# Attention probabilities kept in fp32 through the transpose and the product with z, with two pieces of work moved to GpSimd

## The chip, the cores and the metric

The kernel runs on one core of a Trainium2 chip. The metric is device time in microseconds, from start to end of one launch. Two runs were timed: 361.16 and 361.94 us, median 361.55.

## The reference

Two layers with residuals work on x of shape (16, 32, 32, 32), in fp32. Normalisation `_gn` runs per sample and channel over the 32 x 32 places. Layer 0 is an attention over the 16 samples at each place, with 8 heads of 16 channels:

```python
zn = (z - mu) * rsqrt(var + EPS) * ln_w + ln_b          # layer norm over the 32 channels
q, k, v = zn @ Wq, zn @ Wk, zn @ Wv                     # 8 heads x 16
g = sigmoid(zn @ Wg + bg)
att = softmax(einsum('iabhc,jabhc->ijabh', q, k) / 4, axis=1)
o = einsum('ijabh,jabhc->iabhc', att, v) * g
x1 = x + o @ Wo + bo
# layer 1, on _gn(x1): gated projections a, b; k = einsum('bitc,bjtc->bijc', a, b); norm; gated output
```

## The kernel before, in words

The 1,024 places are taken in NS = 8 groups of 128 (four values of b by 32 of a), in periods j = 0 to 9. A "position" q is one b with four neighbouring a values: 32 positions per group, and a matrix of 64 columns (4 values by 16 samples) per position. Three groups are in work at once. In period j the kernel computes t = zn A (A is Wq times Wk per head, so q and k are never formed), the scores and the exponentials of group j; the softmax's norm of group m = j - 1; and for s = j - 2 the transposed probabilities, u = P zn, the product o = u Wv, the gate og, and the update of x1 in the tile xT. Layer norm runs one group ahead (j + 1). After period 9 comes layer 1, which this change leaves alone except for the sums of x1 that it starts from.

Each engine has its instructions in one fixed order, written by hand in `pe_period`, `dve_period`, `act_period`, `pool_period` and `sp_period`; semaphores tie them together, and an engine that waits holds back all that stands behind. There is no scheduler.

How P travels before: `dve_period` subtracts the maximum from the scores into S_sb (L896), ScalarE takes the exponential in place (L613), VectorE sums (L820) and inverts (L838), GpSimd multiplies (`pool_norm`, L427). Then P is split into two fp16 parts: ScalarE writes the high part into P2 (`p_high`, L601), GpSimd the low part (`p_low`, L433; VectorE does it in period 1). TensorE transposes one position at a time, high and low side by side, 128 columns in fp16 (`pe_PT`, L1194, 32 transposes a period). VectorE copies two of the four banks to PT (L850), ScalarE the other two (L623). `pe_u` makes two fp16 products per position (64 matmuls a period); Z holds zn in a block layout, also in high and low fp16, with each block written twice, so that 128 rows answer to P's high and low parts. ScalarE copies the eight banks of u to u_sb (L593). `pe_o` is 32 fp32 products on 32 x 32 tiles.

The layer norm of group j + 1: GpSimd scales x (`pool_ln_front`, L400, L404); VectorE sums and centres (`dve_ln_centre`, L805, L807); ScalarE squares (L557); VectorE makes the variance (`dve_ln_rstd`, L812, L815); GpSimd raises it to -1/2 and applies it and the weights (`pool_ln_back`, L410 to L416); ScalarE and GpSimd write the two fp16 parts to zn_tok (L567, L420). SyncE stores zn_tok to DRAM and loads it into Z in block form, eight DMAs.

The sums over x1 and x1 squared that layer 1's norm needs: GpSimd squares each group (`pool_sqx`, L440), VectorE reduces both (`dve_stats`, L826, L830).

The eight PSUM banks are shared: t and the gate use banks 0 to 2, the scores 3 and 4, the transposes 5 and 6, u banks 5, 3, 4, 6 in turn, o banks 3 to 6, and bank 7 serves znT and the output.

## Time and profile before

| | us |
|---|---|
| runs, median of 2 | 361.55 |
| the profiled execution | 361.4 |
| its span, first to last instruction | 359.5 |
| TensorE busy | 261.3 (73%) |
| VectorE busy | 259.8 (72%) |
| ScalarE busy | 218.0 (61%) |
| GpSimd busy | 195.9 (54%) |
| TensorE's mean granted clock | 0.937 of full |

The chain that ended last lies for 42% of the span on VectorE, for 39% on TensorE and for 9% on ScalarE. Start and weights take the first 36 us, the ten periods run to about 261 us, layer 1 takes the rest. In the rows below, "PE" is TensorE's matmuls, "PEld" its weight loads, "DVE" VectorE, "ACT" ScalarE, "POOL" GpSimd. A product in fp32 shows as two matmul records.

### The profile page before, as it was taken

The numbers are of one execution on the slowest core, as the hardware profiler recorded it, in microseconds if no ns is written. First come the engines' busy times: TensorE is split into PE (matmuls) and PEld (weight loads), VectorE is DVE, ScalarE is ACT, GpSimd is POOL, SyncE is SP. The second block draws the span as 40 slices with busy tenths as digits, with TensorE's granted clock in tenths as the row PEclk, the third lists the DMA queues.
The fourth block names the chain that finished last, engine by engine and source line by source line (L and its number), as shares of the span: only waits on it lengthen the run. The fifth ranks groups of instructions, "written<-read, shape, count | busy, mean of one in ns | idle before, by whom it ended". The sixth has DMA issues, their size and how long they took to land.

```text
span 359.5 us, 7455 instructions
## 1 busy us (share of the span) xinstructions
PE 261.3 (73%) x2982; PEld 154.9 (43%) x2982; DVE 259.8 (72%) x466; ACT 218.0 (61%) x392; POOL 195.9 (54%) x169
## 2 busy tenths in 40 slices
PE   0076865778788787797796797679628999998723
PEld 0065341673472462473463563456113445444223
DVE  4986789787879888978988858997876513401872
ACT  5535697487687597597596694675324643464601
POOL 6970762799859868958968433366316610000520
PEclk9999999789989999989999899999966999999968
DMA  7100131031220210310310321000000245344106
GB/s 246 23 0 29 31 85 36 2 86 33 65 56 0 76 46 3 89 31 0 89 33 9 82 60 31 0 3 2 2 1 0 58 109 127 118 119 118 58 0 233
DMA packets 34893, 19.66 MB, mean 55 GB/s; under 512 B 21228, under 2 KB 31788, under 8 KB 34860
## 3 DMA queue, kind: packets, MB, share of 16 engines
q1 hardware_dynamic: 34860, 19.20, 19.8%
q8 instruction: 23, 0.38, 0.4%
q14 instruction: 10, 0.08, 0.1%
HBM read 8.71 MB, written 6.29 MB: 42 GB/s over the span
## 4 chain that ended last, share of the span: by engine, by line
DVE 42%; PE 39%; ACT 9%; issue 7%; DMA 1%; DVEq 0%; POOL 0%
PE PS L1125 35%; DVE t_sb L876 6%; DVE nmax L892 5%; DVE S_sb L896 5%; DVE og L869 4%; DVE gn_part L964 3%; DVE sums L820 3%; DVE Z L1112 2%; DVE Z L1116 2%; ACT PP L623 2%; PE PS L1194 2%; PE PS L1389 1%; DVE rden L838 1%; DVE st L830 1%; DVE st L826 1%
## 5 line engine op out<-in xcount | busy, mean ns | idle before, releaser
L1125 PE MATMUL PS<-znT,A_bd 128*128 128x512 f16 x192 | 46.8, 385 | 11.6 <-DVE t_sb L876 10.3
L427 POOL TENSOR_TENSOR S_sb<-S_sb,rden 128x512 f32<-128x512 f32 x32 | 35.5, 1131 | 28.1 <-DVE rden L838 28.1
L876 DVE TENSOR_TENSOR t_sb<-PS,t_sb 128x512 f16<-128x512 f32 x64 | 41.1, 682 | 7.3 <-ACT t_sb L607 6.9
L607 ACT CAST t_sb<-PS 128x512 f16<-128x512 f32 x64 | 36.6, 608 | 15.1 <-PE PS L1125 13.7
L613 ACT ACTIVATE S_sb<-S_sb 128x512 f32<-128x512 f32 x32 | 20.2, 631 | 32.0 <-DVE S_sb L896 32.0
L433 POOL TENSOR_TENSOR PP<-S_sb,PP 128x512 f16<-128x512 f32 x28 | 31.8, 1158 | 11.2 <-ACT PP L601 11.2
L1125 PE MATMUL PS<-zbd,t_sb 128*128 128x64 f16 x768 | 27.7, 196 | 13.2 <-DVE t_sb L876 12.4
L1125 PE MATMUL PS<-PP,Z 128*128 128x128 f16 x512 | 35.4, 238 | 0.2 <-DVE PP L850 0.2
L1125 PEld LDWEIGHTS PS<-zbd,t_sb 128*128 128x128 f16 x768 | 24.9, 100 | 24.3 <-DVE t_sb L876 16.7
L1125 PEld LDWEIGHTS PS<-PP,Z 128*128 128x128 f16 x512 | 34.6, 121 | 1.0 <-issue 0.6
L593 ACT COPY u_sb<-PS 128x512 f32<-128x512 f32 x64 | 33.8, 621 | 1.7 <-PE PS L1125 1.6
L410 POOL TENSOR_TENSOR ln_rs<-ln_ve,minus_half 128x16 f32<-128x16 f32 x7 | 20.4, 2914 | 25.0 <-DVE ln_ve L815 25.0
L1125 PEld LDWEIGHTS PS<-znT,A_bd 128*128 128x128 f16 x192 | 16.7, 98 | 40.1 <-DVE t_sb L876 24.1
L1082 DVE SCALAR_TENSOR_TENSOR u_sb<-S_sb,PS 128x128 f32<-128x128 f32 x64 | 15.8, 290 | 24.3 <-ACT S_sb L755 24.2
L1125 PE MATMUL PS<-W_bd,t_sb 128*128 128x512 f16 x96 | 28.0, 403 | 4.2 <-ACT t_sb L744 4.2
L892 DVE TENSOR_REDUCE nmax<-PS 128x32 f32<-128x512 f32 x32 | 21.5, 671 | 8.5 <-PE PS L1125 8.5
L896 DVE TENSOR_TENSOR S_sb<-PS,nmax 128x512 f32<-128x512 f32 x32 | 22.1, 692 | 3.4 <-DVE nmax L892 0.5
L549 POOL TENSOR_TENSOR col<-col,minus_half 128x1 f32<-128x1 f32 x1 | 0.6, 559 | 43.1 <-DVE col L1099 43.1
L1194 PE MATMUL PS<-ident,PP 128*128 128x128 f16 x256 | 20.2, 233 | 4.5 <-DVE PP L850 2.8
L820 DVE TENSOR_REDUCE sums<-S_sb 128x32 f32<-128x512 f32 x32 | 21.7, 677 | 0.5 <-ACT S_sb L613 0.4
L1194 PEld LDWEIGHTS PS<-ident,PP 128*128 128x128 f16 x256 | 16.2, 104 | 12.3 <-issue 11.7
L869 DVE SCALAR_TENSOR_TENSOR og<-th,PS 128x512 f32<-128x512 f32 x32 | 19.8, 679 | 2.0 <-PE PS L1125 1.9
(198 smaller groups left out, 568.0 us busy)
## 6 DMA issues: line engine op xcount, KB each, us to landing
Z<-zn_dram SPq DMA_DIRECT2D x64, 64.0 KB, 2.9
x_tok<-in_x SPq DMA_DIRECT2D x4, 512.0 KB, 5.6
zn_dram<-zn_tok SPq DMA_DIRECT2D x8, 256.0 KB, 2.0
zbd<-znT SPq DMA_DIRECT2D x32, 64.0 KB, 2.0
k_dram<-og SPq DMA_DIRECT2D x4, 512.0 KB, 3.2
th<-k_dram SPq DMA_DIRECT2D x16, 128.0 KB, 2.8
out_x<-u_sb SPq DMA_DIRECT2D x4, 512.0 KB, 3.7
PP<-u_sb SPq DMA_DIRECT2D x8, 128.0 KB, 2.4
```

What stands on the lines that cost most here:

```text
L410: nc.gpsimd.tensor_tensor(ln_rs[:, par], ln_ve[:, par], minus_half[:, 0:A2 * SB], ALU.pow).then_inc(ln_z, 1)
L427: nc.gpsimd.tensor_tensor(P, P, bcast(rden[:, 32 * k:32 * k + 32], 2, N), ALU.mult).then_inc(p_nrm, 1)
L433: ops.tensor_tensor(P2[:, 8 * k:8 * k + 8, LO], P, P2[:, 8 * k:8 * k + 8, HI], ALU.subtract).then_inc(p_lo, 1)
L593: nc.scalar.copy(u_sb[:, :, 4 * k:4 * k + 4].rearrange("p h q i -> p q h i"), bank_u(k)[:, :].rearrange("p (q h i) -> p q h i", q=4, h=H)) ...
L607: nc.scalar.copy(t_sb[:, HI, :, h], bank_tg(h)[:, :].rearrange("p (q i) -> p q i", i=N)).then_inc(t_hi, 1)
L820: nc.vector.tensor_reduce(sums[:, 32 * k:32 * k + 32], S_sb[:, 8 * k:8 * k + 8] .rearrange("p q a n -> p (q a) n"), op=ALU.add, axis=AX.X) ...
L869: nc.vector.scalar_tensor_tensor(out=og[:, k], in0=th[:, par, k], scalar=1.0, in1=bank_o(k)[:, :], op0=ALU.add, op1=ALU.mult).then_inc(o_o ...
L876: nc.vector.tensor_tensor(t_sb[:, LO, :, h], bank_tg(h)[:, :].rearrange("p (q i) -> p q i", i=N), t_sb[:, HI, :, h], ALU.subtract).then_in ...
L892: nc.vector.tensor_reduce(nmax[:, k % 2], S, op=ALU.max, axis=AX.X).then_inc(s_max, 1)
L896: nc.vector.tensor_tensor(S_sb[:, 8 * k:8 * k + 8].rearrange("p q a n -> p (q a) n"), S, bcast(nmax[:, k % 2], 2, N), ALU.subtract).then_i ...
L1125: return nc.tensor.matmul(o, l, r, start=start, stop=stop)
L1194: last = nc.tensor.transpose(bank_b(k)[:, :].bitcast(f16)[:, 128 * (q % 8):128 * (q % 8) + 128], P2[:, q].rearrange("p k m -> p (k m)"), i ...
```

## The change

P stays in fp32. S_sb is double-buffered, `p_high` and `p_low` are gone, and TensorE transposes S_sb itself, two positions (128 columns) at a time: 16 fp32 transposes a period. ScalarE makes all four copies to PT. Z holds zn in fp32 once, one position of each pair in rows 0 to 63 and the other in rows 64 to 127; u is one fp32 product per position, 64 rows deep, in two row tiles that write different banks, in four groups of eight. SyncE stores the fp32 zc (two DMAs), not zn_tok. The centring of the layer norm goes to GpSimd (`pool_ln_centre`), with VectorE only scaling the sum; VectorE's variance moves from ahead of t to behind its third residual. GpSimd adds x1 and its square into two accumulators (`acc`), and VectorE reduces these once, in period 9.

```diff
@@ pool_ln_centre, new; p_low, gone
+        def pool_ln_centre(pool, j, par):
+            zf = zc[:, par].rearrange("p e b d -> p (e b) d")
+            pool.wait_ge(ln_v, LV * j + 2)
+            nc.gpsimd.tensor_tensor(zf, zf, bcast(ln_mu[:, par], 2, D), ALU.add).then_inc(ln_z, 1)
...
@@ pool_sqx
+            pool.wait_ge(x1_sq, 3 * s)
             nc.gpsimd.tensor_tensor(sqx[:, :], v, v, ALU.mult).then_inc(x1_sq, 1)
+            nc.gpsimd.tensor_tensor(acc[:, 0], acc[:, 0], v, ALU.add).then_inc(x1_sq, 1)
+            pool.wait_ge(x1_sq, 3 * s + 2)
+            nc.gpsimd.tensor_tensor(acc[:, 1], acc[:, 1], sqx[:, :], ALU.add).then_inc(x1_sq, 1)
@@ sp_store, sp_period
+            for r in range(2):
+                sp.dma_start(zn_dram[j, r].rearrange("e n f m -> (n f) e m"),
+                             zc[r::2, par].rearrange("p e b d -> p e (b d)")).then_inc(zn_st[par], 16)
...
-            else:
+            if j >= 2:
                 sp.wait_ge(u_mm, 8 * (j - 1))
@@ act_period
             if B:
+                PT_copy(0)
                 PT_copy(1)
             if A and not early:
                 act_znT(act, j)
             if B:
+                PT_copy(2)
                 PT_copy(3)
-                u_copies(range(4))
+                u_copies(range(8))
             if LN and not early:
                 act_ln_square(act, j + 1, 1 - par)
-            if B:
-                u_copies(range(4, 8))
@@ dve_ln_centre
+            if j == 0:
+                nc.vector.scalar_tensor_tensor(out=z, in0=bcast(ln_mu[:, par], 2, D), scalar=-1.0 / D, in1=z,
+                                               op0=ALU.mult, op1=ALU.add).then_inc(ln_v, 1)
+            else:
+                nc.vector.tensor_scalar(ln_mu[:, par], ln_mu[:, par], -1.0 / D, None, ALU.mult).then_inc(ln_v, 1)
@@ dve_period
-            if stats:
-                dve_stats(dve, s - 1)
...
                 if h == 3 and B:
+                    if LN:
+                        dve_ln_rstd(dve, j + 1, 1 - par)
                     gate_o(range(A2))
@@ pe_PT
-                pe.wait_ge(p_lo, 4 * s + k + 1)
+                pe.wait_ge(p_nrm, 4 * s + k + 1)
                 if k >= 2:
-                    pe.wait_ge(pt_ok[k % 2], 2 * s + 1)
-                for q in range(8 * k, 8 * k + 8):
-                    last = nc.tensor.transpose(bank_b(k)[:, :].bitcast(f16)[:, 128 * (q % 8):128 * (q % 8) + 128],
-                                               P2[:, q].rearrange("p k m -> p (k m)"), ident16[:, :])
+                    pe.wait_ge(pt_ok, 4 * s + k - 1)
+                for i in range(4):
+                    q = 8 * k + 2 * i
+                    last = nc.tensor.transpose(bank_b(k)[:, 128 * i:128 * i + 128],
+                                               S_sb[:, s % 2, q:q + 2].rearrange("p q a n -> p (q a n)"), ident[:, :])
@@ pe_u
-                    mm(o, Zq[:, HI], PT[:, q], True, False)
-                    last = mm(o, Zq[:, LO], PT[:, q], False, True)
-                last.then_inc(u_mm, 1)
+            pe.wait_ge(s_sub, 4 * min(s + 2, NS))
+            for g in range(4):
+                if g < 2:
+                    pe.wait_ge(pt_ok, 4 * s + 3 + g)
+                else:
+                    pe.wait_ge(u_ok, 8 * s + 2 * g - 2)
+                for i in range(4):
+                    for r in range(2):
+                        rows = slice(64 * r, 64 * r + 64)
+                        last = mm(bank_u(2 * g + r)[:, 128 * i:128 * i + 128], Z[rows, par, 4 * i + g],
+                                  PT[rows, 4 * g + i])
+                        if i == 3:
+                            last.then_inc(u_mm, 1)
```

What stands in a row on ScalarE at the beginning of a period, before (the copies to PP are those of PT, then znT, u, the square, t):

```order
L623 COPY PP<-PS 128x1024
L575 COPY znT<-PS 128x1024
L623 COPY PP<-PS 128x1024
L593 COPY u_sb<-PS 128x4x8x16 x4
L557 ACTIVATE sq<-zc 128x512
L593 COPY u_sb<-PS 128x4x8x16 x4
L607 CAST t_sb<-PS 128x32x16 x3
```

and now:

```order
L627 COPY PP<-PS 128x512 x2
L586 COPY znT<-PS 128x1024
L627 COPY PP<-PS 128x512 x2
L605 COPY u_sb<-PS 128x4x8x16 x8
L568 ACTIVATE sq<-zc 128x512
L611 CAST t_sb<-PS 128x32x16 x8
L578 CAST zn_tok<-zc 128x512
L617 ACTIVATE S_sb<-S_sb 128x512
```

There are four copies to PT in place of two, the square stands behind the last copy of u, and the eight casts of t follow each other with the cast of zn_tok behind them, ahead of the first exponential.

On VectorE, from the beginning of a period to the fifth residual of t, before:

```order
L850 COPY PP<-PS 128x1024
L820 TENSOR_REDUCE sums<-S_sb 128x32
L850 COPY PP<-PS 128x1024
L820 TENSOR_REDUCE sums<-S_sb 128x32
L838 RECIPROCAL rden<-sums 128x64
L805 TENSOR_REDUCE ln_mu<-zc 128x16
L807 SCALAR_TENSOR_TENSOR zc<-ln_mu,zc 128x512
L812 TENSOR_REDUCE ln_var<-sq 128x16
L815 TENSOR_SCALAR ln_ve<-ln_var 128x16
L826 TENSOR_REDUCE st<-xT 128x16
L830 TENSOR_REDUCE st<-sqx 128x16
L876 TENSOR_TENSOR t_sb<-PS,t_sb 128x32x16 x3
```

and now:

```order
L818 TENSOR_REDUCE sums<-S_sb 128x32 x2
L833 RECIPROCAL rden<-sums 128x64
L800 TENSOR_REDUCE ln_mu<-zc 128x16
L806 TENSOR_SCALAR ln_mu<-ln_mu 128x16
L864 TENSOR_TENSOR t_sb<-PS,t_sb 128x32x16 x3
L810 TENSOR_REDUCE ln_var<-sq 128x16
L813 TENSOR_SCALAR ln_ve<-ln_var 128x16
L855 SCALAR_TENSOR_TENSOR og<-th,PS 128x512 x4
L864 TENSOR_TENSOR t_sb<-PS,t_sb 128x32x16 x5
```

The copies, the centring and the sums over x1 are gone, and the variance has moved to directly ahead of og.

## Rows read from the trace of the kernel before

**Rows 1.** Two periods: length, busy PE, PEld, DVE, ACT, POOL (count), clock, DMA, GB/s.
```profile
152.74:179.20 26.46, 21.42 (x312) 13.80 (x309) 22.38 (x37) 19.61 (x35) 20.52 (x17) 0.94 0.16 41
179.20:204.30 25.10, 19.66 (x304) 11.87 (x301) 21.82 (x36) 18.78 (x34) 17.56 (x14) 1.00 0.17 44
```

**Rows 2.** Chain of waits, in that period's front: start us, us, what.
```profile
180.10 0.91 ACT znT L575
...
183.88 0.54 ACT sq L557
...
184.44 0.70 DVE ln_var L812
...
186.26 0.96 DVE st L830
```

**Rows 3.** Timeline of that period: start us, us, engine, line, what [idle before].
```profile
177.87 0.74 DVE L905 SCALAR_TENSOR_TENSOR xT<-PS,bo_col,xT 128x512 f32<-128x512 f32 x1
...
180.84 3.73 PE L1125 MATMUL PS<-PP,Z 128*128 128x128 f16 x64
...
181.79 2.08 ACT L593 COPY u_sb<-PS 128x512 f32<-128x512 f32 x4
...
185.16 0.18 DVE L815 TENSOR_SCALAR ln_ve<-ln_var 128x16 f32<-128x16 f32 x1
...
186.14 1.67 ACT L607 CAST t_sb<-PS 128x512 f16<-128x512 f32 x3
...
186.45 2.35 PE L1125 MATMUL PS<-u_sb,Wv_p 32*32 32x512 f32 x64
...
188.94 2.46 DVE L869 SCALAR_TENSOR_TENSOR og<-th,PS 128x512 f32<-128x512 f32 x4
...
190.88 1.26 POOL L416 TENSOR_TENSOR zc<-zc,b_bc 128x512 f32<-128x512 f32 x1
...
197.36 0.63 ACT L613 ACTIVATE S_sb<-S_sb 128x512 f32<-128x512 f32 x1 [1.72 <-DVE S_sb L896]
...
203.50 0.74 DVE L905 SCALAR_TENSOR_TENSOR xT<-PS,bo_col,xT 128x512 f32<-128x512 f32 x1
```

**Rows 4.** The period before it: timeline, and last a window with the granted clock.
```profile
151.41 0.74 DVE L905 SCALAR_TENSOR_TENSOR xT<-PS,bo_col,xT 128x512 f32<-128x512 f32 x1
...
154.59 4.84 PE L1125 MATMUL PS<-PP,Z 128*128 128x128 f16 x64
...
163.64 2.48 DVE L869 SCALAR_TENSOR_TENSOR og<-th,PS 128x512 f32<-128x512 f32 x4 [0.24 <-PE PS L1125]
...
153.50:155.00 1.50, 1.22 (x13) 1.25 (x13) 1.42 (x3) 1.22 (x3) 0.00 (x0) 0.50 0.00 0
```

**Rows 5.** TensorE: fp32 transposes (then min/median/max ns), gate, its loads, layer 1's fp32 products.
```profile
352.20 0.49 PE L1389 MATMUL PS<-ident,Z 128*128 128x128 f32 x3
...
L1389 PE MATMUL PS<-ident,Z x32: 272/293/448, 348.4 to 353.4; 128*128 128x128 f32 x32
...
196.44 0.82 PE L1125 MATMUL PS<-znT,Wg_s 32*128 32x512 f16 x6
...
196.43 0.11 PEld L1125 LDWEIGHTS PS<-znT,Wg_s 32*128 32x128 f16 x4
...
L1125 PE MATMUL PS<-PP,u_sb 128*32 128x128 f32 x128 | 11.8, 553 | 0.0
```

**Rows 6.** Chain of waits in period 1.
```profile
56.90 1.56 DVE PP L433 x2
```

**Rows 7.** Timeline of periods 8 and 9: the gated product.
```profile
241.57 2.48 DVE L869 SCALAR_TENSOR_TENSOR og<-th,PS 128x512 f32<-128x512 f32 x4
...
256.27 2.48 DVE L869 SCALAR_TENSOR_TENSOR og<-th,PS 128x512 f32<-128x512 f32 x4
```

**Rows 8.** Groups by line: busy us, mean ns, idle before.
```profile
L850 DVE COPY PP<-PS 128x1024 f16<-128x1024 f16 x16 | 11.0, 687 | 2.8 <-PE PS L1194 2.8
...
L807 DVE SCALAR_TENSOR_TENSOR zc<-ln_mu,zc 128x512 f32<-128x512 f32 x8 | 8.2, 1028 | 0.3
```

More of the change, by code:

```diff
@@ L255, in build @@
         out_st = sem("out_st")
-        LZ, LV = 7, 4
+        LZ, LV = 8, 4
         LOOPS = (NS - 4) // 2
@@ L275, in wait_zn @@
             if j == 0:
-                engine.wait_ge(ln_0, LZ)
+                engine.wait_ge(ln_0, 7)
             else:
@@ L300, in sp_period @@
                 sp_store(sp, j + 1, 1 - par)
-            else:
+            if j >= 2:
                 sp.wait_ge(u_mm, 8 * (j - 1))
-            sp.wait_ge(zn_st[par], 16 * (half + 1))
-            for copy in range(2):
+            sp.wait_ge(zn_st[par], 32 * (half + 1))
+            for r in range(2):
                 for e in range(A2):
-                    r0 = 64 * copy + N * e
-                    sp.dma_start(Z[r0:r0 + N, par, :, :, e].rearrange("p f k d b -> p f k (d b)"),
-                                 zn_dram[:, :, bass.ds(j, 1), :, e].rearrange("n f s k m -> n (f s) k m")
+                    r0 = 64 * r + N * e
+                    sp.dma_start(Z[r0:r0 + N, par, :, D * e:D * e + D],
+                                 zn_dram[j, r, e].rearrange("n f (b d) -> n (f b) d", b=SB)
                                  ).then_inc(Z_ld[par], 16)
@@ L446, in pool_period @@
                 pool_norm(pool, j - 1, (0, 1))
-            if stats:
+                pool_norm(pool, j - 1, (2, 3))
+            if LN and not (j == 0):
+                pool_ln_centre(pool, j + 1, 1 - par)
+            if j >= 3:
                 pool_sqx(pool, j - 3)
-            if tail:
-                pool_norm(pool, j - 1, (2, 3))
             if LN:
                 pool_ln_back(pool, j + 1, 1 - par)
-            own = tail and not (j == 1)
-            if own:
-                p_low(pool, nc.gpsimd, j - 1, (0, 1))
             if LN:
                 pool_ln_low(pool, j + 1, 1 - par)
-            if own:
-                p_low(pool, nc.gpsimd, j - 1, (2, 3))
         def z1_norm(engine, ops, g, done):
@@ L521, in _ @@
             nc.gpsimd.memset(zbd[:, :, :, :].rearrange("p e k c -> p (e k c)").bitcast(f32), 0.0).then_inc(zeros_z, 1)
-            for k in range(2):
-                nc.gpsimd.memset(Z[:, k].rearrange("p f k e d b -> p (f k e d b)").bitcast(f32), 0.0).then_inc(zeros_z, 1)
+            nc.gpsimd.memset(Zmem[:, 0:4096], 0.0).then_inc(zeros_z, 1)
             pool.wait_ge(gn_ok, 9)
@@ L526, in _ @@
             pool_ln_front(pool, 1, 1)
+            pool_ln_centre(pool, 1, 1)
             pool_clear2()
             for j in range(3):
-                pool_period(pool, j, j % 2, tail=j >= 1, stats=False)
+                pool_period(pool, j, j % 2, tail=j >= 1)
             for it in range(LOOPS):
@@ L622, in PT_copy @@
                 act.wait_ge(pt_mm, 4 * s + k + 1)
-                nc.scalar.copy(PT[:, 8 * k:8 * k + 8].rearrange("p q m -> p (q m)"),
-                               bank_b(k)[:, :].bitcast(f16)).then_inc(pt_ok[1], 1)
+                nc.scalar.copy(PT[:, 4 * k:4 * k + 4].rearrange("p m x -> p (m x)"),
+                               bank_b(k)[:, :]).then_inc(pt_ok, 1)
             if B:
+                PT_copy(0)
                 PT_copy(1)
@@ L644, in act_period @@
                 else:
-                    t_high((0, 1, 2))
-                    p_high((0, 1))
-                    t_high((3, 4))
-                    p_high((2, 3))
+                    t_high(range(6))
                     act_ln_square(act, 2, 0)
-                    t_high((5, 6, 7))
+                    t_high((6, 7))
                 exps((0,))
@@ L661, in act_period @@
             if A:
-                t_high((0, 1, 2))
-            if tail:
-                p_high((0, 1, 2) if A else range(4))
-            if A:
-                t_high(range(3, H))
+                t_high(range(H))
             if LN:
                 act_ln_high(act, j + 1, 1 - par, half + par)
-            if tail and A:
-                p_high((3,))
             if A:
@@ L843, in dve_gate_weights, with dve_period @@
                                     ALU.subtract).then_inc(wprep, 1)
-        def dve_period(dve, j, par, tail=True, B=True, A=True, LN=True, stats=True):
+        def dve_period(dve, j, par, tail=True, B=True, A=True, LN=True):
             s, m = j - 2, j - 1
-            for i, k in enumerate((0, 2)):
-                if B:
-                    dve.wait_ge(pt_mm, 4 * s + k + 1)
-                    nc.vector.tensor_copy(PT[:, 8 * k:8 * k + 8].rearrange("p q m -> p (q m)"),
-                                          bank_b(k)[:, :].bitcast(f16)).then_inc(pt_ok[0], 1)
-                if tail:
-                    dve_sums(dve, m, (2 + i,))
             if tail:
+                dve_sums(dve, m, (2, 3))
                 dve_reciprocal(dve, m, 1)
@@ L1027, in _ @@
             for j in range(3):
-                dve_period(dve, j, j % 2, tail=j >= 1, B=j >= 2, stats=False)
+                dve_period(dve, j, j % 2, tail=j >= 1, B=j >= 2)
             for it in range(LOOPS):
```

139 lines of the change are left out of this document (61 added, 78 removed).

## The prediction

> **What bounds the kernel now.** The windows by stage come first, then the chain of waits, then the timeline of one whole period. The kernel has eight like periods; in the second of the two shown [rows 1] TensorE is busy 19.66 us of 25.10, VectorE 21.82, ScalarE 18.78 and GpSimd 17.56. So no engine is idle enough to be ignored, and VectorE is the fullest. The changed kernel takes from VectorE, per period, two copies of 0.69 (mean 687 ns [rows 8]), two sums over x1, 0.96 each at most [rows 2], and a centring of 1.03 [rows 8], for which a small scaling comes: 4.1 us less. The question is whether the end of a period follows from that.
>
> I split a period at one event, the x1 update on VectorE. It ends at 177.87 + 0.74 = 178.61 and next at 204.24 [rows 3]: 25.63 us. In between there is a second mark, the start of the gated product og at 188.94, 10.33 us after the first mark. I call what lies before og the front and what lies behind it the tail (15.3 us). The tail is VectorE's string: four og, five residuals of t, then maxima, subtractions and sums. The change removes none of these, and none of them waits for what it does remove. So all that it can win or lose in a period lies in the front. There the chain of waits names ScalarE first (the copy of znT, four copies of u, the square), then VectorE (ln_var, the sums over x1), then og [rows 2, 3]. TensorE is no looser: its product u starts at 180.84, the product o follows at 186.45 for 2.35 us and ends at 188.80, just before og starts [rows 3]. Both strings end together, which means that taking 4.1 us from VectorE alone buys nothing here; it only shows how late TensorE and ScalarE are.
>
> Some periods have a spell at the lower clock. The period before that one is such a case, with a mean granted clock of 0.94 against 1.00 [rows 1]. There u takes 4.84 us in place of 3.73; in the stretch around its start the granted clock was 0.50 (1.2 GHz), and TensorE had been waiting for part of the time ahead of it; og starts at 163.64, 11.49 us after the x1 update that ended at 152.15 [rows 4]. Such a spell costs 1.1 to 1.2 us a period.
>
> **The front, step by step (times from the x1 update).**
>
> *Transposes.* 32 in fp16 become 16 in fp32. Three fp32 transposes took 0.49 us at the full clock and one alone 272 ns [rows 5], so they follow each other by 0.11: 16 are 1.8 us, about what 32 in fp16 took. Nothing.
>
> *Their copies.* VectorE made two and ScalarE two; now ScalarE makes all four, at 0.52 each (four fp32 copies of one bank took 2.08 [rows 3]). ScalarE comes free at 0.59, when the last tanh is done. Copies 0 and 1 end at 1.63, znT (0.91 [rows 2]) at 2.54, copy 2 at 3.06, copy 3 at 3.58. The first product u waits for copy 2, since it takes over its bank. It starts at 3.1 instead of 2.23: **0.9 us late**.
>
> *The products u.* 64 in fp16 took 3.73 us. Now there are 32 in fp32, each two matmul records, in two row tiles. The dearest end is a row of fp32 products with 128 columns moved: 64 records in 5.9 us (11.8 for 128 [rows 5]). But there one record lasts 553 ns, against 272 of a transpose of the same length, since operands are read with gaps, and here both are contiguous. The cheapest end is 32 records' worth of 0.107: 3.4 us, if two row tiles stream at once. Six matmuls of 512 columns on two row tiles took 0.82 us [rows 5]; each engine tile did three of 213 ns plus 0.17 of latency, so both streamed at once, and four weight loads there lay inside 0.11 us. That row is the nearest (row tiles, 128 wide), so I take 3.4, **0.85 for each of four groups**, and keep 5.9 and fully serial 6.8 (64 by 0.107) for the range.
>
> The groups cannot run through: group 2 waits for two copies of u, group 3 for four. With 0.2 us of latency the copies run from 4.15 to 6.23 (four), 6.25 to 7.29 (two), 7.35 to 8.4 (two), where before all eight ended at 7.7. The square (0.54) ends at 8.95, three casts of t (1.67 [rows 3]) at 10.6, VectorE's third residual at 11.3.
>
> *The variance* is now taken behind that residual, directly ahead of og: 0.70 [rows 2] + 0.17 us that stood in ScalarE's shadow. og starts at 12.1 to 12.4. TensorE on its own would allow it at 11.7: u ends at 7.2, three t in 2.1, o in 2.35. So **+1.9 us** for each period with a layer norm (j = 2 to 6), at either clock: 9.5. For j = 7, which has none, og waits for TensorE alone: +0.6 at the full clock, +1.7 if the lower clock falls on u; I take +1.0.
>
> *In the tail,* ScalarE's narrow copy of zn now stands ahead of the first exponential and waits for GpSimd. From the end of the variance GpSimd needs 6.8 us (185.16 + 0.18 to 190.88 + 1.26 [rows 3]), so it ends near 12.3 + 6.9 = 19.2 and ScalarE's cast of 1.0 at 20.2. The exponential, 197.36 before, is due at 18.75 + 1.9 = 20.7. It is hidden by 0.5 us. If it were not, the exponential has some more room, since VectorE first does a second subtraction. GpSimd itself loses four subtractions and gains a centring and two adds of 1.05 to 1.27 us; it waits anyway for VectorE. The SyncE queue issues one store more, and its loads of Z wait for u of the same period, long past; Z is read two periods later. Nothing.
>
> **Start and end.** In j = 0 the centring on GpSimd stands ahead of 1.4 us of memsets, which moves its layer norm, ScalarE's cast and the gate weights by +0.5. In j = 1 VectorE loses two pairs of subtractions, 1.56 us for the first [rows 6], and a centring; the gain is between 0 and 3.8 (2 x 1.56 + 0.7), and since the square then waits for GpSimd's centring and the last casts for the square, I take -1.3. In j = 8 VectorE sets og at 241.57 [rows 7] behind its weights; it loses 3.3 us, but the eight copies of u and o permit about 240.8: -0.7. In j = 9 og comes 0.9 earlier than 256.27 [rows 7], then a pair of sums stands between og and the x1 update, +0.9: 0.
>
> **The sum:** 9.5 + 1.0 + 0.5 - 1.3 - 0.7 = +9.0. The profiled execution took 361.4 us (span 359.5, 1.9 around it), 0.15 below the median of 361.55. So 361.4 + 9.0 = 370.4, and I say **370.5 us**. A measurement here tells 2% (7.2 us: under 354.3, over 368.8) from no change.
>
> **The rivals.**
>
> *A second load waits for the first matmul of its tile (or the tiles take turns).* An fp32 product is two records on one tile, so if the second's weight load can't start before the first has streamed, each record costs 0.107 + 0.107 and u takes 6.8 us. Against 3.4 that moves o by 3.3 us, less 1.1 that ScalarE hides: +2.2 in six periods, +3 in the last two, and each group is exposed at the lower clock too: 370.5 + 13 + 6 = 390. Against it: the four loads inside 0.11 us go to two tiles, two to each. 10%. The Trainium skill, "TensorE: Matmul & The Clock Gate", section "The mechanism" (row/col tiling), states that a weight load overlaps matmuls in flight only if its row group differs. By that rule this case would be the sum; the row of the four loads speaks against it.
>
> *The delay is taken in, and the clock stays up.* The lower clock came in about five of eight stretches of this kind (one is shown [rows 4]). If denser fp32 work keeps TensorE at 2.4 GHz in all of them, 5 x 1.1 comes back: 365, no measurable change. For it: TensorE waits less ahead of u. Against it: it now waits between groups. 22%.
>
> *Faster: VectorE was the bound.* If ScalarE is ready earlier than I lay out (copies 0 and 1 ahead of the last tanh's end can't be, but the groups' waits can vanish) and the clock stays up, og is set by TensorE's own work: 0.6 + 1.8 + 3.4 + 2.1 + 2.35 = 10.0. That is 0.3 under now in a period at full clock, 1.4 in one with a spell: 2 x 0.3 + 4 x 1.4 = 6.2, with 1.3 of j = 1 and 2 of the last two, less 0.5: 352.4. It decides at one place: the first u no later than 2.5 us after the x1 update. ScalarE's order puts znT ahead of copy 2, which speaks plainly against it. 7%.
>
> *GpSimd late.* If its operations stretch by a fifth beside VectorE, ScalarE's cast reaches past the exponential by 0.9 and takes VectorE's sums along: 5 x 1 on top, 375.5. 6%.
>
> **How the numbers follow.** My forecast has 55% and by itself spans 365 to 376 (1.1 to 2.7 a period, start and end within 1.5). The range 362 to 380 holds it, the second and the fourth rival (83%), and leaves out 352 and 390. Slower: 40 of the forecast's 55, the 10 and the 6, some of the second's (2): 58%. Same: 35%. Faster: 7%.
>
> **What would show it.** In the profile after: the first u about 3.1 us behind the x1 update with ScalarE's copy as releaser; u in four pieces over some 4 us with 64 records; og 12.1 to 12.4 behind the update, released by ln_ve or o; period 27.5 us; the tail still 15.3. Wrong would be: u in one piece over 6 us or more (first rival), a clock of 1.0 in all front stretches (second), a tail shorter than 15 us (then I misread what the tail waits for), or ScalarE waiting for GpSimd at its cast (fourth).

## The result, and the profile after

The changed kernel takes 368.44 us in the median of 11 runs (367.26 to 372.53), the kernel before 360.08 (358.66 to 361.94, 10 runs). The ratio is 1.026, with an interval of 1.0215 to 1.0304: slower, by 8.4 us between the medians. Medians are over all executions of a kernel, ratios over those in the faster of its two states alone, so the two need not divide out. The profiled execution took 372.5 us at a mean clock of 0.925, with a span of 370.3 where before had 359.5; seven others took 367.3 to 368.4 us at a mean clock of 0.943 to 0.961.

| busy us | before | after |
|---|---|---|
| TensorE | 261.3 | 263.6 |
| VectorE | 259.8 | 239.4 |
| ScalarE | 218.0 | 203.2 |
| GpSimd | 195.9 | 181.0 |

Three engines have 15 to 20 us less to do, and the kernel is slower. The timeline of the period that answers to [rows 3] says where (start us, us, engine, line, what, in brackets the idle time before it and what ended it):

```profile
183.48 0.74 DVE L894 SCALAR_TENSOR_TENSOR xT<-PS,bo_col,xT 128x512 f32<-128x512 f32 x1
...
184.70 1.06 ACT L627 COPY PP<-PS 128x512 f32<-128x512 f32 x2
...
185.64 1.03 ACT L586 COPY znT<-PS 128x1024 f16<-128x1024 f16 x1
...
186.54 1.10 ACT L627 COPY PP<-PS 128x512 f32<-128x512 f32 x2
...
187.31 2.06 PE L1115 MATMUL PS<-PP,Zmem 64*128 64x128 f32 x32 [0.77 <-ACT PP L627]
...
189.60 2.14 PE L1115 MATMUL PS<-PP,Zmem 64*128 64x128 f32 x32 [0.23 <-ACT u_sb L605]
...
190.79 2.05 ACT L605 COPY u_sb<-PS 128x512 f32<-128x512 f32 x4 [0.27 <-PE PS L1115]
...
192.73 0.64 ACT L568 ACTIVATE sq<-zc 128x512 f32<-128x512 f32 x1
...
193.72 2.35 PE L1115 MATMUL PS<-u_sb,Wv_p 32*32 32x512 f32 x64
193.88 1.89 DVE L864 TENSOR_TENSOR t_sb<-PS,t_sb 128x512 f16<-128x512 f32 x3 [6.72 <-ACT t_sb L611]
...
195.68 0.68 DVE L810 TENSOR_REDUCE ln_var<-sq 128x16 f32<-128x512 f32 x1
...
196.39 0.17 DVE L813 TENSOR_SCALAR ln_ve<-ln_var 128x16 f32<-128x16 f32 x1
196.48 1.88 DVE L855 SCALAR_TENSOR_TENSOR og<-th,PS 128x512 f32<-128x512 f32 x3
...
203.41 1.08 ACT L578 CAST zn_tok<-zc 128x512 f16<-128x512 f32 x1 [1.70 <-POOL zc L427]
...
204.92 0.63 ACT L617 ACTIVATE S_sb<-S_sb 128x512 f32<-128x512 f32 x1 [0.43 <-DVE S_sb L885]
```

The x1 update ends at 184.22. The first u starts 3.09 us behind it, u comes in two pieces of 32 records with a wait of 0.23 between them, VectorE idles 6.72 us until the first casts of t are there, and og starts at 196.48, 12.26 us behind the update against 10.33 in [rows 3]. Of these 1.93 us, 0.86 are the later start of u, and 0.70 its length (4.43 us from its start to its end, where it was 3.73). The o that follows ends 0.41 ahead of og; before, it ended 0.14 ahead. The chain of waits of this stretch, by line, reads:

```profile
by line: ACT u_sb L605 25.0%; PE PS L1115 19.3%; DVE t_sb L864 15.2%; ACT PP L627 11.8%; ACT znT L586 7.4%; ACT S_sb L617 5.1%; DVE ln_var L810 4.9%; ACT th L622 4.7%; ACT sq L568 4.2%; ACT t_sb L611 3.9%; issue 2.9%; DVE og L855 0.4%; DVE 
```

ScalarE's pieces sum to 62% of it. VectorE's freed time is idle time now. From the end of one x1 update to the end of the next it is 27.22 us, where it was 25.63 in [rows 3]. In the window by engines, the period is at the full clock (length, busy PE, PEld, DVE, ACT, POOL, clock, DMA, GB/s):

```profile
183.50:211.44 27.94, 20.62 (x292) 12.48 (x292) 19.36 (x34) 18.28 (x33) 17.29 (x14) 1.00 0.15 31
```

The ends of the x1 updates cut the difference of the two profiled executions into parts (measured: the x1 updates start at 99.45, 229.62 and 259.89 before, at 101.81, 237.50 and 270.81 after):

| | predicted | measured |
|---|---|---|
| up to the end of j = 2 | 0.5 - 1.3 + 1.9 = +1.1 | +2.4 |
| j = 3 to 7 | 4 x 1.9 + 1.0 = +8.6 | +5.5 |
| j = 8 and 9 | -0.7 | +3.0 |
| behind | 0 | -0.1 |
| sum | +9.0 | +10.8 |

One new thing stands in j = 9. VectorE casts the biases of layer 2 there, while GpSimd clears two buffers:

```profile
256.88 8.14 DVE L930 CAST b_s<-b_r 128x128 bf16<-128x128 f32 x1
...
256.78 1.27 POOL L452 TENSOR_TENSOR acc<-acc,sqx 128x512 f32<-128x512 f32 x1
...
257.98 3.51 POOL L543 MEMSET x_tok<- 128x4096 f32 x1
...
261.43 3.51 POOL L545 MEMSET PP<- 128x4096 f32 x1
...
265.38 0.23 DVE L930 CAST b_s<-b_r 128x128 bf16<-128x128 f32 x1
...
266.59 2.48 DVE L855 SCALAR_TENSOR_TENSOR og<-th,PS 128x512 f32<-128x512 f32 x4
```

A cast of 0.23 us took 8.14: it began beside GpSimd's last add and ended when both memsets were over. og stands behind it, 12.25 us after the x1 update, against 10.34 before [rows 7].

### The profile page after: what moved, and what is told of

Its sections match the earlier page's. It is cut to its first block, busy times and chain, and to the rows that moved or that the text cites. A ratio compares the mean times of both kernels' runs of the same rounds, so it can differ in the third digit from the quotient of the medians.

```text
span 370.3 us, 7135 instructions
## 1 busy us (share of the span) xinstructions
PE 263.6 (71%) x2854; PEld 152.6 (41%) x2854; DVE 239.4 (65%) x434; ACT 203.2 (55%) x376; POOL 181.0 (49%) x160
## 4 chain that ended last, share of the span: by engine, by line
DVE 40%; PE 36%; ACT 16%; issue 5%; DMA 1%; POOL 0%; DVEq 0%
PE PS L1115 32%; DVE t_sb L864 7%; ACT u_sb L605 5%; DVE nmax L881 5%; DVE S_sb L885 4%; DVE og L855 4%; DVE gn_part L953 3%; DVE sums L818 3%; DVE b_s L930 3%; ACT PP L627 2%; ACT t_sb L611 2%; DVE Zmem L1102 2%; DVE Zmem L1106 2%; PE PS L1380 1%; ACT S_sb L617 1%
## 5 line engine op out<-in xcount | busy, mean ns | idle before, releaser
L1115 PE MATMUL PS<-znT,A_bd 128*128 128x512 f16 x192 | 47.0, 387 | 11.1 <-DVE t_sb L864 10.8
L438 POOL TENSOR_TENSOR S_sb<-S_sb,rden 128x512 f32<-128x512 f32 x32 | 33.1, 1058 | 40.5 <-DVE rden L833 40.5
L1115 PE MATMUL PS<-PP,Zmem 64*128 64x128 f32 x512 | 34.8, 287 | 6.1 <-ACT PP L627 4.1
L1115 PE MATMUL PS<-zbd,t_sb 128*128 128x64 f16 x768 | 28.9, 200 | 13.6 <-DVE t_sb L864 12.8
L605 ACT COPY u_sb<-PS 128x512 f32<-128x512 f32 x64 | 32.9, 595 | 9.3 <-PE PS L1115 9.3
L1115 PEld LDWEIGHTS PS<-zbd,t_sb 128*128 128x128 f16 x768 | 26.1, 102 | 24.7 <-DVE t_sb L864 16.7
L1115 PEld LDWEIGHTS PS<-PP,Zmem 64*128 64x128 f32 x512 | 31.9, 194 | 9.6 <-issue 6.0
L881 DVE TENSOR_REDUCE nmax<-PS 128x32 f32<-128x512 f32 x32 | 21.5, 673 | 10.8 <-PE PS L1115 10.8
L1185 PE MATMUL PS<-ident,S_sb 128*128 128x128 f32 x128 | 19.3, 298 | 5.5 <-ACT PP L627 5.5
L627 ACT COPY PP<-PS 128x512 f32<-128x512 f32 x32 | 17.4, 597 | 8.2 <-PE PS L1185 8.2
L622 ACT ACTIVATE th<-PS,bg_h 128x512 f32<-128x512 f32 x32 | 20.7, 678 | 1.7 <-PE PS L1115 1.7
```

What stands on the lines that cost most here:

```text
L438: nc.gpsimd.tensor_tensor(P, P, bcast(rden[:, 32 * k:32 * k + 32], 2, N), ALU.mult).then_inc(p_nrm, 1)
L605: nc.scalar.copy(u_sb[:, :, q:q + 7:2].rearrange("p h q i -> p q h i"), bank_u(k)[:, :].rearrange("p (q h i) -> p q h i", q=4, h=H)).then_ ...
L622: nc.scalar.activation(th[:, par, k], bank_tg(H + k)[:, :], ACT.Tanh, bias=bg_h[:, :], scale=0.5).then_inc(g_th, 1)
L627: nc.scalar.copy(PT[:, 4 * k:4 * k + 4].rearrange("p m x -> p (m x)"), bank_b(k)[:, :]).then_inc(pt_ok, 1)
L881: nc.vector.tensor_reduce(nmax[:, k % 2], S, op=ALU.max, axis=AX.X).then_inc(s_max, 1)
L1115: return nc.tensor.matmul(o, l, r, start=start, stop=stop)
```

## The experiments

All times are medians; ratios are to the kernel before on the same chip. Its medians were 359.83 us beside the first four, 359.92 beside the second four and 360.11 beside the last four. "Front" is the time from the end of the x1 update to the start of og, as in the prediction.

**1. Two copies of P^T back on VectorE.**

```
@@ act_period
-                PT_copy(0)
                 PT_copy(1)
...
-                PT_copy(2)
                 PT_copy(3)
@@ dve_period
+            for i, k in enumerate((0, 2)):
+                if B:
+                    dve.wait_ge(pt_mm, 4 * s + k + 1)
+                    nc.vector.tensor_copy(PT[:, 4 * k:4 * k + 4] ..., bank_b(k)[:, :]).then_inc(pt_ok[0], 1)
```

> The changed kernel, with two of the four copies to PT given back to VectorE. Theory (ScalarE's string sets the front): ScalarE loses 1.06 us ahead of u, the first u starts about 2.3 us behind the x1 update in place of 3.09, og about 11.4 to 11.6 in place of 12.26, the tail stays 14.97. That is 0.7 to 0.9 us in each of six periods and up to 1 in j = 8: 5 to 6 us faster than the changed kernel, about 363. Rival (VectorE was and is the bound, the copies on it cost what they take): 1.3 us more per period, about 376.

Measured: 366.28 us, ratio 1.0217 (1.0168 to 1.0266); the profiled span is 363.0. That is 2.2 us off the changed kernel's median, where I had expected 5 to 6, and the two intervals overlap; the gain is read from the trace at its place. The first u starts at 2.25 instead of 3.09, and og 11.42 behind the update in each of four periods instead of 12.26:

```profile
178.10 0.74 DVE L898 SCALAR_TENSOR_TENSOR xT<-PS,bo_col,xT 128x512 f32<-128x512 f32 x1
...
181.09 2.06 PE L1119 MATMUL PS<-PP,Zmem 64*128 64x128 f32 x32 [0.42 <-DVE PP L843]
...
187.50 2.35 PE L1119 MATMUL PS<-u_sb,Wv_p 32*32 32x512 f32 x64
...
190.26 2.48 DVE L859 SCALAR_TENSOR_TENSOR og<-th,PS 128x512 f32<-128x512 f32 x4
```

So 0.84 us of the front came from the copies that went to ScalarE, and it passes to og undiminished: from the update of j = 2 to that of j = 7 the trace is 4.2 us shorter (131.50 against 135.69), five times 0.84. TensorE's o ends at 189.85; the last 0.4 us before og are the variance.

**2. The variance ahead of the residuals.** The square goes ahead of the last two copies of u.

```
-                u_copies(range(8))
+                u_copies(range(6))
...
+            if B:
+                u_copies((6, 7))
@@ dve_period
                 dve_ln_centre(dve, j + 1, 1 - par)
+                dve_ln_rstd(dve, j + 1, 1 - par)
```

> The changed kernel, with ScalarE's square put behind the sixth copy of u and VectorE's variance ahead of the residuals of t, as before the change. Theory: VectorE waits 6.7 us ahead of its first residual, so the variance is free there, and og then waits for the product o alone: 11.85 behind the x1 update in place of 12.26, 0.4 us in each of five periods, 2 us in all; GpSimd's layer norm ends earlier too. Rival (the variance stands on the path by its full 0.87 us): 0.87 x 5 = 4.4 us.

Measured: 369.80 us, ratio 1.0284 (1.0219 to 1.0348): no gain over the changed kernel. In the one full period whose front was at the full clock, the front was 11.84, 0.42 less. In the others it was 12.4 to 12.6, with TensorE at the lower clock for a part of each, which in the changed kernel it was in none of them. One of them:

```profile
181.50:195.00 13.50, 11.50 (x153) 8.17 (x153) 6.74 (x12) 10.24 (x19) 10.26 (x9) 0.87 0.09 21
```

Eight fp32 transposes took 1.85 us there, 1.12 in the changed kernel. So the variance costs 0.4 at the full clock, and in this execution the gain is lost to spells at the lower clock, of the kind that the kernel before has [rows 4]. That the spells came because of the edit is not shown: experiment 12 has the variance in the same place and none of them in its full periods.

**3. GpSimd's memsets wait for the weights of layer 2.**

```
+            pool.wait_ge(wprep2, 37)
             nc.gpsimd.memset(bbd[1].rearrange("p n j c -> p (n j c)"), 0.0).then_inc(bbd_z, 1)
```

> The changed kernel, with GpSimd's two memsets of 4,096 fp32 columns (3.5 us each) held back until VectorE has finished the bias pieces of period 9. Theory: the casts on VectorE stand still while GpSimd writes these memsets (8.14 us for two that take 0.23 each when nothing is beside them). Without them og of period 9 starts when the product o is done, near 264.2 in place of 266.59: 2.3 us faster, about 366. Rival (the casts are slow for a reason of their own, or the memsets held back now delay layer 1): no gain, or a loss of up to 3 us.

Measured: 369.63 us, ratio 1.030 (1.0252 to 1.0348). In the trace the repair works: the cast that took 8.14 takes 1.25, still beside an add of GpSimd, the one behind it 0.23. og of j = 9 starts 9.90 behind the update and waits for TensorE, and the fronts of the full periods are 12.26 as in the changed kernel:

```profile
255.78 1.25 DVE L931 CAST b_s<-b_r 128x128 bf16<-128x128 f32 x1
...
257.39 0.23 DVE L931 CAST b_s<-b_r 128x128 bf16<-128x128 f32 x1
...
258.62 3.51 POOL L544 MEMSET x_tok<- 128x4096 f32 x1 [1.68 <-DVE B L940]
...
263.14 2.48 DVE L856 SCALAR_TENSOR_TENSOR og<-th,PS 128x512 f32<-128x512 f32 x4 [4.58 <-PE PS L1116]
```

The profiled span fell by 4.0 us, but the median of the runs shows nothing of it. I take the 2.35 us in j = 9 from the trace alone; that the whole kernel got faster by it is not shown.

**4. The sums over x1 back on VectorE.**

```
@@ dve_period
+            if j >= 3:
+                dve_stats(dve, s - 1)
@@ pool_sqx
-            nc.gpsimd.tensor_tensor(acc[:, 0], acc[:, 0], v, ALU.add).then_inc(x1_sq, 1)
...
-            nc.gpsimd.tensor_tensor(acc[:, 1], acc[:, 1], sqx[:, :], ALU.add).then_inc(x1_sq, 1)
```

> The changed kernel, with the sums over x1 back on VectorE, one pair in each period as before the change (GpSimd squares only). Theory (VectorE waits in the front, 6.7 us): the 1.9 us are free in every period, the tail is unchanged; only period 9 changes, where the two sums over the accumulators no longer stand between og and the x1 update but a pair stands ahead of the bias pieces: within 1 us of the changed kernel. Rival (VectorE's load sets the period): 1.9 us more in five to six periods, about 10 us slower, 378.

Measured: 366.41 us, ratio 1.0233 (1.0165 to 1.0301). The fronts of the full periods stay at 12.26: VectorE takes 2 us of sums back for nothing. The fronts of j = 8 and 9 fall to 10.52 and 10.50, from 11.74 and 12.25. In j = 9 the sums delay the casts until the first memset is over; the copies of B behind them then take 4.30 us beside the second.

**5. The row tiles one after the other.** All matmuls of row tile 0 of a bank pair, then all of tile 1; the work is the same.

```
-                for i in range(4):
-                    for r in range(2):
+                for r in range(2):
+                    for i in range(4):
```

> The fp32 product u is issued with all eight matmuls of the first row tile of a bank ahead of the eight of the second, in place of alternating between the two tiles; nothing else changes. My theory: the 57 ns per record of the changed kernel comes from two row tiles that run beside each other, so without the alternation a record takes about 107 ns; a half of u takes about 3.4 us instead of 2.06, u ends about 2.7 us later, the front grows from 12.26 to about 14.5 and the run by 15 to 22 us (385 to 392). Rival: a 64-row fp32 product simply costs 57 ns in any order (its 32 columns are short); then the halves stay at 2.06 to 2.14 us, the front at 12.26, and the time within 2 us of the changed kernel.

Measured: one run of 375.76 us. The 64 records of u come in one piece:

```profile
188.63 5.17 PE L1115 MATMUL PS<-PP,Zmem 64*128 64x128 f32 x64 [0.77 <-ACT PP L627]
```

That is 81 ns for a record, between the 64 of an alternated half (2.06 / 32) and the 107 to 112 by which the records of one tile follow each other within its run. My number (3.4 us a half) was wrong: a run of eight records on one tile still overlaps in part with the run on the other. u ends 0.74 us later (5.17 us in place of 4.43, the wait between the halves gone), but og had stood 0.41 behind o for the variance, so the front grows by 0.32 only. What it does tell: alternation is worth 0.7 us a period in u, and the time of u in the changed kernel is that of two tiles that stream side by side.

**6. Four repairs together.** Experiments 1 and 3, the variance ahead of the residuals with the square behind the copies, and every second copy of u on VectorE.

```
-                u_copies(range(8))
+                u_copies((0, 2, 4, 6))
@@ dve_period, behind the scaling of the mean
+                for k in (1, 3, 5, 7):
+                    dve.wait_ge(u_mm, 8 * s + k + 1)
+                    nc.vector.tensor_copy(u_sb[...], bank_u(k)[...]).then_inc(u_ok[1], 1)
```

> The changed kernel with four repairs together: copies 0 and 2 of P^T back on VectorE, copies 1, 3, 5, 7 of u on VectorE, the variance of the next norm ahead of the residuals on VectorE, GpSimd's memsets held back until the layer-2 weights are cast. My theory, from the trace with the P^T copies alone repaired (front 11.42: second half of u waits 0.24, og waits 0.41 behind the variance): front about 10.8, period about 25.8, j = 9 repaired by 2.3; about 358.5 us, that is no change against the kernel before (ratio 0.993 to 1.003). Rival 1: what the change removed from VectorE shows now that nothing else holds the front; front 10.1 or less, 352 us, ratio 0.98. Rival 2: VectorE, given back the copies, is late for the residuals or the variance; front 11.4 or more, over 362 us.

Measured: 366.40 us, ratio 1.0243 (1.0193 to 1.0293). The theory missed by 8 us; the second rival is right. VectorE comes to u behind its sums, its reciprocal and its mean, so TensorE's second half waits 0.89 instead of 0.23. And a second thing appears:

```profile
186.04 1.28 DVE L856 COPY u_sb<-PS 128x512 f32<-128x512 f32 x2
...
186.86 2.06 PE L1126 MATMUL PS<-PP,Zmem 64*128 64x128 f32 x32 [0.89 <-DVE u_sb L856]
...
190.43 1.28 POOL L452 TENSOR_TENSOR acc<-acc,sqx 128x512 f32<-128x512 f32 x1
...
190.79 0.95 DVE L812 TENSOR_SCALAR ln_ve<-ln_var 128x16 f32<-128x16 f32 x1
```

An operation of 16 columns, 0.17 us in the changed kernel, took 0.95 and ended with GpSimd's add. Fronts of the full periods: 11.56 to 11.78.

**7. The kernel before without the sums over x1** in the looped periods.

```
-            if stats:
+            if stats and j in (NS, NS + 1):
                 dve_stats(dve, s - 1)
```

> The kernel before with VectorE's sums over x1 and its squares left out in the periods where the loop runs over the first layer's positions (the sums are then of three positions only): it takes off VectorE's queue, and off nothing else, 2.1 us a period, more than the change took off in all. My theory: VectorE's freed time was not on the path that sets the front; fronts stay at 10.33 at full clock, time within 1 us of the kernel before (ratio 0.997 to 1.001). Rival: VectorE was what set the pace, then 1 us or more in each of five periods goes, 354 us, ratio 0.985.

Measured: 359.05 us, ratio 1.0019 (0.9981 to 1.0057). The fronts at the full clock are 10.17 and 10.18, from 10.33. Work of 2 us a period, taken from the fullest engine, moves og by 0.15. VectorE's load was not what set the front of these periods. The front of j = 8, where the sums are still made, is 13.04 at the full clock, from 11.21: VectorE's weight pieces for layer 2, which set og there, now lie beside all four of GpSimd's low parts, where before they had begun ahead of them and were nearly done:

```profile
232.90 4.54 POOL L433 TENSOR_TENSOR PP<-S_sb,PP 128x512 f16<-128x512 f32 x4 [2.36 <-ACT PP L601]
...
235.29 2.22 DVE L926 TENSOR_TENSOR W_bd<-w_f,W_bd 32x64 f16<-32x64 f32 x2
```

Two such pieces take 0.35 us when nothing is beside them.

**8. The kernel before with the memsets waiting**, as in experiment 3.

> The kernel before with GpSimd's two memsets held back until VectorE has cast the second layer's weights, as done before for the changed kernel (where og of j = 9 came 2.3 us earlier). My theory: before, the casts that lie beside the memsets are hidden behind TensorE's front (og of j = 9 at 10.33), so nothing is gained: within 0.7 us of the kernel before (ratio 0.998 to 1.002), and the copies of B take 0.91 us instead of 4.19. Rival: the stretched copies hold back the variance or og before as well, then 1 to 3 us faster.

Measured: 358.69 us, ratio 1.0003 (0.9972 to 1.0035). The copies of B take 0.92 us in place of 4.19, and og of j = 9 starts 9.38 behind the update in place of 10.34:

```profile
250.43 0.92 DVE L951 COPY B<-b_s 1x512 bf16<-1x512 bf16 x3
...
254.19 2.48 DVE L870 SCALAR_TENSOR_TENSOR og<-th,PS 128x512 f32<-128x512 f32 x4 [2.85 <-PE PS L1126]
```

So the memsets delayed og by 1 us in the kernel before too, which I had not expected; one microsecond is below what the runs can tell.

**9. Only the GpSimd part of the change, on the kernel before.**

```
-            if stats:
-                pool_sqx(pool, j - 3)
             if tail:
                 pool_norm(pool, j - 1, (2, 3))
+            if LN and not (j == 0):
+                pool_ln_centre(pool, j + 1, 1 - par)
+            if j >= 3:
+                pool_sqx(pool, j - 3)
```

and `pool_sqx`, `dve_ln_centre` and `dve_stats` as in the change.

> The kernel before (P in two fp16 parts, u in fp16) with only the GpSimd part of the change: the centring of the next norm and the sums of x1 on GpSimd. My theory: GpSimd, which before still makes P's low parts, becomes late: 1.05 of centring and 1.27 twice of sums go ahead of the variance's power, and the squares of x1 move behind the second pair of normalizations, so the low parts come about 3.7 us later, subtractions 2 and 3 of the scores wait for them and the tail grows by 1.5 to 3 us in each of six full periods: 369 to 378, ratio 1.025 to 1.05. Rival 1: GpSimd has the room (it idled ahead of the power), only the casts beside the memsets in j = 9 cost as they do in the changed kernel: 359 to 362. Rival 2: VectorE's freed 2.6 us a period were worth something: under 356.

Measured: 373.28 us, ratio 1.0344 (1.0301 to 1.0387). The size is as expected, the place is not, so the theory falls. The tail is 14.96 us, against 14.97 in the changed kernel, and j = 3 to 7 together are only 0.5 us longer than before (102.98 to 233.68, against 99.45 to 229.62). Of the span's 12.1 us more, 8.7 lie in j = 8 and 9 (fronts 15.65 and 12.88), and 3.5 ahead of the end of j = 2. The front of four full periods is 11.42:

```profile
189.37 0.63 ACT L577 ACTIVATE sq<-zc 128x512 f32<-128x512 f32 x1 [1.21 <-POOL zc L410]
...
191.99 2.35 PE L1147 MATMUL PS<-u_sb,Wv_p 32*32 32x512 f32 x64 [1.18 <-ACT u_sb L613]
...
243.40 4.56 POOL L439 TENSOR_TENSOR PP<-S_sb,PP 128x512 f16<-128x512 f32 x4
244.52 1.17 DVE L941 CAST Wgo_bd<-w_f 32x32 f16<-32x32 f32 x1
...
246.87 1.13 DVE L941 CAST Wgo_bd<-w_f 32x32 f16<-32x32 f32 x1
...
250.07 1.28 DVE L887 SCALAR_TENSOR_TENSOR og<-th,PS 128x512 f32<-128x512 f32 x2
```

In the full periods the square, which stands ahead of ScalarE's last four copies of u, waits 1.21 us for GpSimd's centring, and TensorE's o waits for those copies. In j = 8 VectorE's weight casts of 0.17 us take 1.1 to 1.3 beside GpSimd's adds and subtractions, and og is behind them.

**10. Only the P part of the change.** The changed kernel with `pool_sqx`, `dve_ln_centre` and `dve_stats` of before, and no centring on GpSimd.

> The changed kernel with the centring and the sums of x1 back on VectorE as before: only P in fp32, its transposes, u in row tiles and all four P^T copies on ScalarE are left of the change. My theory: the loss belongs to ScalarE's copies, which stand ahead of u, and stays: front 11.9 to 12.3 in the full periods; the variance comes ahead of og, so up to 0.4 us a period may come back, and the casts of j = 9 no longer stall on the memsets (about 2 us back, as with the sums on VectorE); 364 to 367, ratio 1.012 to 1.02. Rival: the GpSimd part was half of the loss or more; then 360 to 363.

Measured: 365.87 us, ratio 1.015 (1.011 to 1.0191). Fronts of the full periods 12.26 and 12.27, as in the changed kernel; 10.52 and 10.50 in j = 8 and 9.

**11. Copies of P^T split, memsets waiting** (experiments 1 and 3 together).

> The changed kernel with P^T copies 0 and 2 back on VectorE and GpSimd's memsets held back until the layer-2 weights are cast; the copies of u stay on ScalarE. My theory, by the two runs with one of these each: front 11.42 in the full periods, no waits for u copies but 0.24, j = 9 at 9.9 to 10.4 in place of 12.26; span about 361 and time about 363 (ratio 1.005 to 1.012), faster than the combined version, whose u copies on VectorE came late behind VectorE's sums. Rival: as in the runs with one repair, TensorE's clock falls in some fronts once they are shorter and gives half of it back: 365 to 367.

Measured: 365.30 us, ratio 1.0126 (1.0082 to 1.017). Fronts 11.42, 10.18 in j = 9; the time lies in the rival's range, but not for its reason: the clock did not fall in the fronts of the full periods. It was low at the very start instead (mean granted clock of the window from 48 to 55 us; first this run, then experiment 1):

```profile
48.00:55.00 7.00, 6.83 (x70) 4.28 (x71) 4.23 (x7) 5.41 (x12) 3.89 (x4) 0.54 0.31 57
```

```profile
48.00:55.00 7.00, 5.80 (x77) 3.28 (x77) 5.87 (x10) 6.57 (x15) 4.36 (x4) 1.00 0.36 69
```

These two kernels differ only in a wait of j = 9, 200 us later, and their x1 updates of j = 2 start at 101.45 and 98.95. So that spell, worth 2.5 us, comes and goes between executions. It does not seem to be spread evenly: the traces of the changed kernel and of experiments 2, 3, 4, 5, 6 and 11 have it (clock 0.51 to 0.56 in this window), and experiment 9 too (0.60); those of experiments 1, 10 and 12 don't, and none of the three traces of the kernel before and of experiments 7 and 8 does. Whether the change makes it likelier is not shown.

**12. As 11, with the variance ahead of the residuals.**

> As the run with the P^T copies split and the memsets held back, and the variance of the next norm ahead of the residuals on VectorE (the square stays behind the copies of u). My theory: og waits for TensorE's o instead of the variance: front 11.0 to 11.1 in place of 11.42, but the residuals start 0.3 to 0.4 later and the scores behind them too, so that the period changes by less than 0.2: time as that run's within 1 us. Rival: the whole 0.4 a period comes through: 2 to 2.5 us faster than that run.

Measured: 364.19 us, ratio 1.0106 (1.0068 to 1.0144), the best version of the change, and still slower than the kernel before by its interval, though by less than the 2% that a measurement here is taken to tell. Its intervals don't part it from experiment 11. The front was 11.00 in one full period, as expected, and 11.77 in three. The first two rows are of a period with 11.77, the others of the one with 11.00, in which GpSimd makes its first accumulation:

```profile
188.16 1.28 POOL L452 TENSOR_TENSOR acc<-acc,sqx 128x512 f32<-128x512 f32 x1
188.48 0.99 DVE L812 TENSOR_SCALAR ln_ve<-ln_var 128x16 f32<-128x16 f32 x1
```

```profile
106.97 1.04 POOL L446 TENSOR_TENSOR acc<-xT 128x512 f32<-128x512 f32 x1
...
109.08 0.18 DVE L812 TENSOR_SCALAR ln_ve<-ln_var 128x16 f32<-128x16 f32 x1
```

Where the scaling of the variance (16 columns) falls beside GpSimd's add it takes 0.8 us longer, and the residuals and og behind it are later by as much.

## Why the prediction was right, and where it was not

The time (370.5, range 362 to 380) holds the median of 368.44, and slower was the likeliest. Its mechanism is shown by experiments 1, 7 and 10: the front is set by ScalarE's and TensorE's strings and not by VectorE's load, and the copies ahead of u make it longer. They are 0.84 of the 1.93 us; the longer u, 0.70, is read from the trace and has no experiment of its own. The sizes of the steps are mixed: j = 3 to 7 came out 3.1 us under my sum, j = 8 and 9 3.7 over it, the start 1.3 over it. That the total lies so near is in part luck.

*Transposes, copies, first u.* Right: 3.09 us behind the update (3.1 predicted), with ScalarE's copy as releaser. Experiment 1 takes back 0.84 of the 0.9.

*The products u.* 64 records, 2.06 and 2.14 us with 0.23 between them, where I had four pieces with longer waits. A half is 0.36 over my 1.7. The chance for serial tiles was rightly small: they would have taken 6.8 us. The Trainium skill, "TensorE: Matmul & The Clock Gate", section "The mechanism", ties the overlap of a weight load to another row group. The trace of experiment 5 doesn't agree with a full wait within a tile: with eight records in a row on one tile, each with its own weight load, they follow each other by 107 to 112 ns, and a record takes 81 ns on average over both tiles.

*og at 12.1 to 12.4.* Right: 12.26, by the variance, which experiments 1, 2 and 12 size at 0.4 at the full clock.

*"At either clock", +1.9 a period.* This is the step that failed. At the full clock it is +1.93 (12.26 against 10.33). But before had a spell at the lower clock in some fronts (11.15 to 11.72), the changed kernel had none in j = 3 to 7, and there the change costs 0.5 to 0.8. Over j = 3 to 7 that makes +5.5, not +8.6. It is the clock half of my second rival, without its other half, that the delay is taken in. The rival's sign, a clock of 1.0 in the front stretches, came in these five and not in j = 8 (0.86). Experiment 2 has the reverse: with the front shortened by the variance, spells came into most fronts. But with it shortened by the copies (experiments 1 and 11), or by both (experiment 12), none came in the full periods, so the cause of a spell is not settled.

*j = 7.* +0.68 measured (11.83 against 11.15), +1.0 predicted. The 11.15 had a spell in it. Clock for clock the difference is larger: in experiments 7 and 9, where u is fp16 as before and the clock is full, the front of j = 7 is 10.17 to 10.18, so it is about +1.65, where I had +0.6.

*Start.* +2.4 in the profiled execution, where I had +1.1. The trace of the changed kernel has the spell from 48 to 55 us, that of the kernel before has not (first after, then before):

```profile
48.00:55.00 7.00, 6.80 (x69) 4.21 (x70) 3.82 (x7) 5.31 (x12) 3.57 (x4) 0.52 0.27 45
```

```profile
48.00:55.00 7.00, 5.50 (x77) 3.03 (x71) 6.16 (x11) 6.58 (x12) 3.85 (x4) 1.00 0.48 126
```

Experiment 11 shows that such a spell of 2.5 us comes and goes with the same code. Without it the sum over the profile is +8.3, close to the +8.4 of the medians, and the start is about -0.1. But the kernel before varies there too: in experiment 7, with the same code up to there, the x1 update of j = 2 starts at 97.17 in place of 99.45. So what the change itself does to the start is not settled.

*j = 8 and 9.* -0.7 predicted, +3.0 measured. In j = 9 I priced VectorE's casts without their neighbour. Before, the stretched copies of B in the same place took 4.19 us; I had looked at the start of og alone [rows 7]. Experiments 3 and 8 show the cause: without the memsets beside them both kernels have og earlier, by 2.35 and 0.96. The pair of sums between og and the x1 update costs 0.6 (4.97 against 4.37), where I had 0.9. In j = 8 the changed kernel's clock was 0.86 and its front 11.74. With the sums on VectorE (experiments 4 and 10) it was 10.52, at clock 1.00 in both. With the sums on GpSimd (1, 2, 3, 11, 12) it was 11.59 to 11.94, at 0.85 to 0.86, and in experiments 5 and 6 13.69 and 12.80, at 0.75 and 0.87. But the front of the kernel before, with its sums on VectorE, was at 0.85 too (11.21). Why the clock falls there stays open.

*The tail.* 14.97 instead of 15.3, under the 15 that I had named as a sign that I misread it. I had: 15.30 is the tail of the one period of [rows 3], and the other four full ones of the kernel before have 14.95 to 14.97. In that one VectorE waits 0.46 ahead of its last subtraction:

```profile
196.59 2.27 POOL L433 TENSOR_TENSOR PP<-S_sb,PP 128x512 f16<-128x512 f32 x2
...
202.89 0.69 DVE L896 TENSOR_TENSOR S_sb<-PS,nmax 128x512 f32<-128x512 f32 x1 [0.46 <-DVE nmax L892]
```

GpSimd's low parts had ended 4 us earlier (198.86), so it was not for them; what it waited for is not shown. So the change leaves the tail as it is. ScalarE does wait for GpSimd at its cast of zn (1.70 us, my sign of the fourth rival), but the cast ends at 204.49, and the exponential at 204.92 waits for VectorE's subtraction.

*Third rival, VectorE was the bound.* Refuted by experiment 7 (0.15 us a period) and by VectorE's new idle time.

*The parts.* The P part alone costs 1.5% (5.8 us); with the GpSimd part 2.6%. The GpSimd part on the old kernel costs 3.4%. So the two are not additive. By the traces, the change moved the square behind all copies of u, which hides GpSimd's centring, and drops GpSimd's low parts, beside which VectorE's casts stall; no experiment takes these two apart.

## What to carry to other kernels

Work taken from the fullest engine is worth what the next wait on the path allows. Here it was 0.15 us for 2 us, while two copies moved onto the engine ahead of TensorE cost 0.84 each period. Before a small copy, cast or scaling of VectorE is put on the path, look at what GpSimd does in the same microsecond. And read a gain from the trace at its place as well as from the total: spells at the lower clock, worth 1 to 2.5 us here, come and go and can hide it.
